# Graph network on one core: Sheaf's sums by source and a part of Typed's fetches on TensorE, longer loops

### Which function is being tuned?

```python
x = x + gat(relu(layernorm(x)), edges)           # two attention layers: 3 heads of 16, then 1 of 32
x = x + rgcn(relu(layernorm(x)), edges, type8)   # two layers, weights by 8 edge types, mean by (dst, type)
h = relu(layernorm(x)); xs, xd = h[src], h[dst]  # Sheaf
Fs = householder(mlp([xs, xd])); Fd = householder(mlp([xd, xs]))
msg_s = coef * (L_sd @ xd); msg_d = coef * (L_sd.T @ xs)
x = x + relu(h - zeros.at[src].add(msg_s) - zeros.at[dst].add(msg_d))
h = relu(layernorm(x))                           # Typed: 90 edge types
e = concat([h[src] @ Ws.T, attr @ Ws.T, h[dst] @ Ws.T]) @ Wa.T
x = x + segment_sum(einsum("ei,eio->eo", h[src], W_rel[type]) * e, dst)
```

### What was edited?

Three things change. In the attention, relation and Typed passes the loops of TensorE and VectorE hold three pairs of chunks (ROUND), and the pairs that are left over stand behind the loop. In Sheaf, all 52 columns of rows are gathered by GpSimd; of the messages, 20 columns are scattered to memory, with a wait at every fourth column, and 32 are summed on TensorE: VectorE lays out low one-hots and the message in its high place, and 21 matmuls a column add them up in PSUM over the whole pass. In Typed, GpSimd gathers 36 columns in place of 52; for 16, TensorE finds the node's row and looks up the 16 x 16 matrix of the edge's type in three parts (24 matmuls a column), and VectorE multiplies and reduces them.

```diff
+ROUND = 3
...
-                with dve.Fori(1, NCH // 2 - 1) as i:
+                def pair(i):
                     o = Order(dve, dve_o, (i - 1) * per + base)
                     turn(o, At(i, 1))
                     turn(o, At(i + 1, 0))
                     assert o.n == per, (o.n, per)
+                whole = (NCH // 2 - 2) // ROUND * ROUND
+                with dve.Fori(1, 1 + whole, ROUND) as i:
+                    for d in range(ROUND):
+                        pair(i + d)
+                for i in range(1 + whole, NCH // 2 - 1):
+                    pair(i)
                 o = Order(dve, dve_o, (NCH // 2 - 2) * per + base)
                 turn(o, At(NCH // 2 - 1, 1), last=True)
...
-                with pe.Fori(1, NCH // 2) as i:
+                def pair(i):
                     for k in range(2):
                         for n in range(f.halves):
                             f.find(pe, At(i, k), n)
+                whole = (NCH // 2 - 1) // ROUND * ROUND
+                with pe.Fori(1, 1 + whole, ROUND) as i:
+                    for d in range(ROUND):
+                        pair(i + d)
+                for i in range(1 + whole, NCH // 2):
+                    pair(i)
             @block.scalar
             def _(act):
...
-SPE = 36
+SPE = 32
 SJP = J - SPE
-SG = SPE // QC
-SN = 2 * SG
+SN = SPE // 2
 NQ13 = J // QC
-CUTS = (0, 12, 24, 36, J)
+CUT = SJP // 2
+CUTS = (0, CUT, SJP)
...
-                    for j in range(J):
-                        r = j % NSUM
-                        if not (first and j < NSUM):
-
-                            pool.wait_ge(summed[k][r], i * (16 * per_table) + 16 * (j // NSUM))
+                    for j in range(SJP):
+                        if j % NSUM == 0 and not (first and j == 0):
+
+                            pool.wait_ge(summed[k], i * (16 * SJP) + 16 * j)
                             pool.sem_inc(g.gate, 1)
-                        pool.indirect_dma_start(g.by_src[k][r], rows(to_row[k][:, j:j + 1]), to_add[k][:, j, 0:FD],
-                                                None, compute_op=ALU.add).then_inc(summed[k][r], 16)
-                        if gathers is not None and j % 3 == 2 and j // 3 < SJP:
-                            gather(gathers, j // 3)
-                        if j == J // 2 and not (first and k == 0):
+                        pool.indirect_dma_start(g.by_src[k][j % NSUM], rows(to_row[k][:, j:j + 1]),
+                                                to_add[k][:, j, 0:FD], None, compute_op=ALU.add).then_inc(summed[k], 16)
+                        if gathers is not None:
+                            for m in range(j * J // SJP, (j + 1) * J // SJP):
+                                gather(gathers, m)
+                        if j == NSUM - 1 and not (first and k == 0):
                             b = a.prev()
-                            for r in range(NSUM):
-                                pool.wait_ge(summed[b.k][r], (b.turn + 1) * (16 * per_table))
+                            pool.wait_ge(summed[b.k], (b.turn + 1) * (16 * SJP))
                             pool.sem_inc(to_add_free[b.k], 1)
                 for a in (At(0, 0), At(0, 1), At(1, 0)):
                     ready_to_gather(a, fresh=a.turn == 0)
...
+                def lay(a, n, fresh=False):
+
                     if not fresh:
-                        dve.wait_ge(found, 2 * (a.c * SG + q) - 2)
-                    hot = low_hot[(a.k * SG + q) % 2]
-                    for n in range(NLO):
-                        last = dve.tensor_scalar(hot[:, n, :], low[a.k][:, q * QC * P:(q + 1) * QC * P],
-                                                 g.low_f[:, n:n + 1], None, ALU.is_equal)
-                    last.then_inc(low_built, 1)
-
-                def spread_high(o, a):
-                    dve.wait_ge(high_in_s[a.k], a.turn * 16 + 16)
-                    o.step(dve.tensor_tensor(high_hot[a.k][:, :, :],
+                        dve.wait_ge(put_down, a.c * SN + n - 1)
+                    if n == 0:
+                        dve.wait_ge(shortened, a.c * 3 + 3)
+                    for c in range(2):
+                        m = 2 * n + c
+                        dve.tensor_scalar(low_hot[n % 2][:, c, :], all_low[:, :], low[a.k][:, m:m + 1], None,
+                                          ALU.is_equal)
+                        last = dve.tensor_tensor(
+                            laid[n % 2][:, c, :, :, :],
+                            pieces[a.k][:, :, SJP + m, 0:FD].unsqueeze(2).to_broadcast([P, 3, NHI, FD]),
+                            high_hot[a.k][:, m, :].unsqueeze(1).unsqueeze(3).to_broadcast([P, 3, NHI, FD]), ALU.mult)
+                    last.then_inc(laid_out, 1)
+
+                def prepare(o, a):
...
+                def put(a, n, cols, last=False):
+
+                    if cols.start == 0:
+                        pe.wait_ge(laid_out, a.c * SN + n + 1)
+                    for c in cols:
                         for part in range(3):
                             for k in range(NLO):
-                                last = pe.matmul(found_ps[n % 2][:, c, 0:W * NHI], hot[:, k, col * P:(col + 1) * P],
-                                                 short.column(part, k), start=part == 0 and k == 0,
-                                                 stop=part == 2 and k == NLO - 1)
-                    last.then_inc(found, 1)
+                                done = pe.matmul(by_low[k // 2][:, k % 2, 0:NHI * FD],
+                                                 low_hot[n % 2][:, c, k * P:(k + 1) * P],
+                                                 laid[n % 2][:, c, part, :, :].rearrange("p h f -> p (h f)"),
+                                                 start=False,
+                                                 stop=last and n == SN - 1 and c == 1 and part == 2 and
...
+class TypedFinder(Finder):
+
+
+    def __init__(self, s, g, sources, columns, types):
+        super().__init__(s, g, sources, FD + 1, columns, 256)
+        self.type_rows = [s.sb(f"types{k}", [P, columns * P], I32) for k in range(2)]
+        self.type_hot = [s.sb(f"typehot{k}", [P, QC * P], BF16) for k in range(2)]
+        self.kinds = s.sb("kinds", [P, 3, FD, FD], BF16)
+        self.mapped = s.sb("mapped", [P, 2, FD, FD])
+        self.kind_ps = [s.ps(f"kindp{k}", [P, 2, FD, FD]) for k in range(2)]
+        self.type_in = [s.sem(f"types_in{k}") for k in range(2)]
+        self.kinds_in, self.kinds_ready, self.looked, self.applied = (
...
+    def look(self, pe, a, n, first=False):
+
+        H = a.c * self.halves + n
+        if not (first and n < 2):
+            pe.wait_ge(self.applied, H - 1)
+        hot = self.type_hot[(a.k * self.groups + n // 2) % 2]
+        for c in range(2):
+            col = (n % 2) * 2 + c
+            for part in range(3):
+                last = pe.matmul(self.kind_ps[n % 2][:, c, :, :].rearrange("p o i -> p (o i)"),
+                                 hot[:, col * P:(col + 1) * P],
+                                 self.kinds[:, part, :, :].rearrange("p o i -> p (o i)"), start=part == 0,
+                                 stop=part == 2)
+        last.then_inc(self.looked, 1)
+
+    def apply(self, dve, o, a, n, rows_t, fresh=False):
+
+        H = a.c * self.halves + n
+        j = self.first_col + 2 * n
+        if not fresh:
+            dve.wait_ge(self.applied, H)
+        dve.wait_ge(self.taken, H + 1)
+        dve.wait_ge(self.looked, H + 1)
+        o.link(dve.tensor_tensor(self.mapped[:, :, :, :], self.kind_ps[n % 2][:, :, :, :],
+                                 rows_t[a.k][:, j:j + 2, 0:FD].unsqueeze(2).to_broadcast([P, 2, FD, FD]), ALU.mult))
+        dve.tensor_reduce(rows_t[a.k][:, j:j + 2, 0:FD], self.mapped[:, :, :, :], AX.X, ALU.add)\
+            .then_inc(self.applied, 1)
+
+
+def typed_attention_pass(nc, g, name, columns, sources, table, expand, types, attr, attr_w, sums_d):
...
+                    for j in range(JG):
+                        pool.indirect_dma_start(rows_t[a.k][:, j, :], None, table, rows(index[a.k][:, j:j + 1]))\
+                            .then_inc(gathered[a.k], 16)
+                for k in range(2):
...
+                def turn(a, first=False):
+                    for n in range(f.halves):
+                        f.find(pe, a, n, first)
+                        f.look(pe, a, n, first)
+                turn(At(0, 0), first=True)
+                turn(At(0, 1))
+                def pair(i):
                     for k in range(2):
-                        rows_, at = b.rows[k], b.extra[k][2]
-                        b.wait_extra(dve, i, k)
-                        o.link(dve.tensor_copy(keep_ps[:, :], b.keep[k]))
-                        o.step(scan_sum(dve, dst_part[k][:, :], keep_ps[:, :], b.extra[k][1][:, :, 0],
-                                        dst_part[1 - k][:, J - 1:J]))
-                        o.link(dve.tensor_tensor(at[:, :, :], at[:, :, :],
```

(88 more changed lines are left out.)

425 lines of the change are left out of this document (244 added, 181 removed).

### Where does the old version spend its time?

How to read it: one execution, slowest core, us unless ns; L and a number is a source line. 1 busy time by engine, 2 the same in 40 slices (tenths; PEclk the granted TensorE clock), 3 DMA queues, 4 the chain that set the end, 5 groups by cost and what they waited for, 6 DMA issues and landing times. The chain is left out here.

```text
span 36489.7 us, 418371 instructions
## 1 busy us (share of the span) xinstructions
PE 20034.0 (55%) x155012; PEld 14957.1 (41%) x155012; DVE 15505.3 (42%) x40197; ACT 1449.6 (4%) x3069; POOL 19497.7 (53%) x17828
## 2 busy tenths in 40 slices
PE   1655654666665455555455555588898997100000
PEld 0444442222222344444344444588888887000000
DVE  3444444333334344444333333466666666311010
ACT  0000000000000000000000000011111111000000
POOL 2444444444443444444344444488888888477776
PEclk9777776777777677777677777799999998555555
DMA  3111111111111100000000000122222222411111
GB/s 70 38 41 39 42 39 28 26 26 26 27 26 26 23 20 20 20 20 19 21 17 17 17 17 16 25 40 36 36 39 36 36 40 29 97 20 20 19 20 16
DMA packets 1707125, 1084.63 MB, mean 30 GB/s; under 512 B 1291531, under 2 KB 1565931, under 8 KB 1672139
## 3 DMA queue, kind: packets, MB, share of 16 engines
q0 software_dynamic: 934304, 199.11, 8.7%
q1 hardware_dynamic: 661867, 435.33, 5.1%
q10 hardware_dynamic: 110016, 437.07, 3.1%
HBM read 607.13 MB, written 462.62 MB: 29 GB/s over the span
## 5 line engine op out<-in xcount | busy, mean ns | idle before, releaser
L867 PE MATMUL gat_e_found<-gat_e_parts,gat_e_lowhot 128*128 128x266 bf16 (+1 forms) x36456 | 6555.7, 331 | 4032.1 <-issue 3863.1
L940 POOL DMA_INDIRECT gat_e_rows<-att_t,gat_e_index x4712 | 4462.0, 947 | 5935.9 <-DVEq L996 4510.6
L690 POOL DMA_INDIRECT rgcn_e_rows<-rel_t,rgcn_e_index x4464 | 4225.3, 947 | 5992.6 <-DVE rgcn_e_sums L646 4547.4
L1748 PE MATMUL rgcn_e_found<-rgcn_e_parts,rgcn_e_lowhot 128*128 128x224 bf16 x41664 | 5101.2, 275 | 3688.6 <-issue 3682.6
L867 PEld LDWEIGHTS gat_e_found<-gat_e_parts,gat_e_lowhot 128*128 128x128 bf16 x36456 | 3636.0, 101 | 6951.2 <-issue 5212.1
L1748 PEld LDWEIGHTS rgcn_e_found<-rgcn_e_parts,rgcn_e_lowhot 128*128 128x128 bf16 x41664 | 4116.2, 102 | 4821.9 <-issue 4708.9
L2018 POOL DMA_INDIRECT bysrc<-sheaf_e_toadd,sheaf_e_torow x3224 | 5176.6, 1606 | 1345.1 <-issue 869.0
L2257 PE MATMUL sheaf_e_found<-sheaf_e_parts,sheaf_e_lowhot 128*128 128x238 bf16 x46872 | 5305.1, 274 | 955.0 <-DVE sheaf_e_lowhot L2069 477.6
L2257 PEld LDWEIGHTS sheaf_e_found<-sheaf_e_parts,sheaf_e_lowhot 128*128 128x128 bf16 x46872 | 4695.8, 102 | 1410.8 <-issue 589.2
L690 POOL DMA_INDIRECT typed_e_rows<-typed_t,typed_e_index x3224 | 3425.3, 1062 | 1073.7 <-issue 1060.2
L831 DVE TENSOR_TENSOR gat_e_picked<-gat_e_found,gat_e_highhot 128x532 f32<-128x532 f32 (+1 forms) x868 | 766.0, 883 | 6006.2 <-PE gat_e_found L867 2728.5
(11 more groups left out here) (457 smaller groups left out, 16831.9 us busy)
## 6 DMA issues: line engine op xcount, KB each, us to landing
sheaf_e_allsrc<-src_d ACTq DMA_DIRECT2D x62, 1664.0 KB
sumsatt<-gat_e_sums ACTq DMA_DIRECT2D x62, 1404.0 KB
gat_e_rows<-att_t,gat_e_index POOLq DMA_INDIRECT x4712
typed_t<-typed_p_y SPq DMA_DIRECT2D x98, 765.0 KB
rgcn_e_rows<-rel_t,rgcn_e_index POOLq DMA_INDIRECT x4464
sheaf_e_low<-low_d SPq DMA_DIRECT2D x62, 1152.0 KB
sumsatt<-gat_e_sums ACTq DMA_DIRECT2D x62, 1092.0 KB
rgcn_e_low<-low_d SPq DMA_DIRECT2D x124, 512.0 KB
```

The lines of the kernel that those rows point to most:

```text
L690: pool.indirect_dma_start(self.rows[k][:, j, :], None, table, rows(self.index[k][:, j:j + 1]))\
L867: last = pe.matmul(self.found_ps[n % 2][:, c, 0:self.width * NHI], hot[:, k, col * P:(col + 1) * P], self.table.column(part, k), start=par ...
L940: pool.indirect_dma_start(rows_t[a.k][:, j, :], None, table, rows(index[a.k][:, j:j + 1]))\
L1748: last = pe.matmul(found_ps[q % 2][:, c, 0:NHI * FD], low_hot[q % 2][:, n, c * P:(c + 1) * P], short.column(part, n), start=n == 0 and par ...
```

### How fast was the old version?

| | |
|---|---|
| median of 3 runs | 36505.69 us (36503.9 to 36523.64) |
| profiled execution, its time and span | 36491.41 us, 36489.7 us |
| PE busy | 20034.0 us (55%) |
| DVE busy | 15505.3 us (42%) |
| POOL busy | 19497.7 us (53%) |
| ACT busy | 1449.6 us (4%) |
| one gather in Sheaf (L2002) | 1071 ns |
| Sheaf's finding matmuls (L2257) | 46872, 5305.1 us busy, 128x238 |
| 500 to 23000 us | attention and relation passes |
| 23150 to 31000 us | Sheaf's pass |
| 31900 to 36300 us | Typed's pass |

### Faster or slower?

The edit cost 0.6% of the run time.

The changed kernel took 36731.37 us (median, 36694.12 to 36765.08) beside 36504.79 us for the kernel before: ratio 1.006, 95% interval 1.0049 to 1.0071. It is 0.6% slower. The profiled execution spans 36679.6 us, 190 us more than that of before.

A forecast was written before the change was run, and what follows sets the result against it. TensorE, held while GpSimd gathers, was taken to bound the attention, relation and new Typed passes, and GpSimd to bound Sheaf. Sum: 36.5 - 0.2 (loops) - 0.8 (Sheaf) + 0.7 (Typed) = 36.2 ms, range 30000 to 38000 us.

The forecast's parts named there:

- Typed, +0.5 to +0.9 ms, taken as +0.7: Typed pass: 384 matmuls meet TensorE's hold during gathers, so a chunk goes from 72.7 to 81 to 88 us.
- The rival by which six-chunk loops would free TensorE: Attention and relation passes: about 52 us a chunk without the hold, total towards 28 ms; chance one in five.
- Loops, -0.2 ms: All looped passes, two thirds in four passes: longer loops save 2.5 us of loop end in each of 31 rounds.
- Sheaf, -0.8 ms: Sheaf pass: GpSimd's 20 scatters and 52 gathers take 110 us; a chunk goes from 125 to 112 us, 62 chunks.
- A strong way to slower: Sheaf pass: GpSimd, now mostly gathering, starves TensorE there too; a chunk takes 150 us, the kernel 38.5 ms.

### Why the prediction missed

**The outcome.** The kernel became 0.6% slower (36731 for 36505 us), and I had it 0.8% faster at 36200. The main cause of the slower kernel is Typed's pass, where 16 of 52 columns moved from GpSimd to TensorE: its stage went from 4690 to 5408 us (+718), while Sheaf's went from 9065 to 8514 (-551) and the attention and relation passes moved by +23. The sum of these is +190 us, the difference of the two traces; the medians differ by 227. With Typed as it was and all else changed, the ratio to the kernel before was 1.001 and 1.000 in two sets of runs and Typed's stage 4689 us; with the new Typed and two-chunk loops it was 1.019 in both and Typed's stage 5437 and 5435 us. In these two sets the kernel before itself took 36812 and 36853 us.

**The steps that failed.** The forecast had the right size for Typed, the term that makes the kernel slower, and too much on the other side. The longer loops were to save 200 us and cost 23; Sheaf's new form was to save 800 us and saved 551, as a scatter, priced at 1.91 us with the idle time before it, took 2.26. Together that is 0.47 ms, enough to turn the sign.

**Typed, +0.5 to +0.9 ms, taken as +0.7: right.** I read from the relation pass that TensorE nearly stands while GpSimd gathers, so that 16 columns moved from GpSimd to TensorE add to its chunk. Measured 72.7 to 83.3 us a chunk. With 32 of 384 matmuls left a chunk took 59.9 us, with 1 of 36 gathers left 42.7; the whole takes 84 us, where two overlapping engines would need little more than the longer. The rival by which six-chunk loops would free TensorE, at one in five, did not come: its "issue" time before the relation passes' finding matmuls went from 3683 to 3495 us and no further.

**Loops, -0.2 ms: wrong.** The loops of TensorE and VectorE were made three times longer, and I took 2.5 us a round off for fewer loop ends. The step was a reading of two intervals between dense runs of matmuls, 87.9 and 90.4 us, as an alternation with the loop's end every second chunk. Six intervals are 87.9, 90.4, 87.8, 87.8, 90.7, 87.9: no end every second chunk. Six-chunk loops made a chunk of the second attention pass 89.6 us for 88.8, and the passes changed by +23 and +54 us in two pairs of traces, and in two further sets of runs the kernel with six-chunk loops had its last row found 18 and 64 us later than that with two-chunk loops. The instructions are fetched again as the longer loops run, 24.0 MB for 10.9 in all, in packets of 16.4 KB (165 of them between 13000 and 17000 us, in the relation passes, where the kernel before had none), and this bought nothing. The Trainium skill, Runtime: NRT & Kernel Launch, section Instruction fetch mechanics, says that an engine's instructions are refilled in 16 KiB blocks and that a taken branch out of the window costs a fetch, a reason it gives for unrolling; the packet's size agrees, and no gain from fewer branches shows here.

**Sheaf, -0.8 ms: right in sign, too large.** In Sheaf 20 columns are scattered in place of 52 and 52 gathered in place of 16, the other sums are TensorE's. The chunk was to fall from 125 to 112 us and fell to 115.4. The gathers were priced well (70.2 us for 71.8), the scatters were not: I priced 20 at 1.61 + 0.3 us (52 of them had been at 1.61 + 0.36), and they took 1.74 us with 0.52 idle before each, 45.1 us for 38.2. That idle time, up to 15.6 us at once, is for the most part without a named releaser; by the code a scatter can wait for the places that VectorE writes and for earlier scatters, and which of them it is was not found. A strong way to slower was TensorE held in Sheaf too, with a chunk of 150 us; it came in a small part. TensorE's idle "issue" time before Sheaf's sums or finding matmuls went from 46 to 187 us in 6000 us. In the runs where the kernel before itself stood at 36812 and 36853 us the gain was gone or nearly so: the new Sheaf took 8974 to 9052 us there, and the old one, worked out from the whole, 9038 and 9097. Why is open.

**What holds TensorE: its price right, its cause open.** That gathers hold TensorE was read rightly; why they do was not found. While the gathers of a chunk were written TensorE fell from 97 to 4 matmuls in 10 us. With a wait for landing at every fourth gather it did 51 matmuls in 5 us while four gathers were written, the chunk fell from 84 to 67 us, and the whole kernel to 35655 us, 2.4% under the kernel before. So the writing alone doesn't stop it. A queue of gathers not yet landed doesn't either: with TensorE held, each gather's packets had ended 1.1 us after it was written, in the first as in the 36th. Nor does the fetching of instructions: with two-chunk loops TensorE did 4 matmuls in 10 us in Typed's pass, and between 33500 and 36500 us not one packet of instructions was moved. And in Sheaf 78 gathers and scatters in 120 us without a pause left TensorE its 829 matmuls. Left are the pace of the gathers (one in 1.25 us where it is held, one in 1.5 and 1.7 us where it is not) and what a wait or a scatter between them does; one distance of the waits was tried. The Trainium skill, Perfetto Trace Analysis, section DMA Instruction — SWDGE (GPSIMD), says that such an instruction's end in the profile is the end of writing descriptors and not of the movement. The trace agrees: the fourth gather ended at 34020.58 us and the wait for its landing let go 2.15 us later.

### What carries over to other kernels?

Before moving columns from a gathering engine to TensorE, look at windows of 5 to 10 us: if the matmuls stop while gathers are issued, the two add (here 45 + 43 us made 84) and the move did not pay, until the gathers waited for their landing now and then (here every fourth, 84 to 67 us; no other distance was tried). Before you call a queue the cause, look at when its packets end. Read a loop's cost from many periods, at least three times the loop's own length, not from two. Take a stage's gain only from kernels of one set of runs, with the kernel before among them, and from more than one set: Sheaf gained 551 and 676 us in two sets and at most some 100 in two others.

### What did the runs show of the hardware?

Indirect gathers of GpSimd, one every 1.25 us without a wait, nearly stop TensorE and VectorE: TensorE goes from 97 to 4 matmuls in 10 us, VectorE stands up to 8.5 us between two of its own operations. With a wait for landing at every fourth gather neither was seen. The gathers were not queued up meanwhile: their packets ended 1.1 us after the writing throughout.

When the hold sets in goes rather with what TensorE has done than with time or gathers. Counted from the end of a run's first gather (medians), it came after 47 matmuls and 5.0 us in the first relation pass of the kernel before, after 61 and 6.3 us in the changed kernel's Typed, and after 70 and 13.7 us in the second attention pass. At the start of Sheaf 15 gathers were written before TensorE's first matmul, and it still did 75 at full pace. What runs out there is not shown.

The same kernel took 36513 us in one set of runs and 36812 in another on the same chip, and 36853 in a third on another chip; what differs was not found.
